# Interleaving the first attention blocks, an earlier expert softmax, and a Hankel read turned forward

## The edit

In the scan stage the loads of the expert logits and of sigma are issued ahead of the other batches' x, and the expert softmax runs before the first step sizes are taken. In the first unit the z of the other direction is projected and copied later, and the first shared decay no longer waits for it. The group norm's last SiLU moves from ahead of the attention blocks to behind block 6 of batch 0. The first four blocks of batch 0 run between its own scores and the projections of batch 1. The Hankel rows are 528 long in place of 514, and the convolution reads them with step +1 and writes its output columns backward.

```diff
@@ scan stage, SyncE: before load_x(1, B, x_in), was behind the attention weights
+                for j, name in enumerate(("log_weights", "gumbel")):
+                    sp.dma_start(e.logits[:, j, :], bass.AP(ins[name].tensor, 0, [[0, 128], [1, EXPERTS]])
+                                 ).then_inc(e.logits_in, 16)
+                sp.dma_start(e.sigma[:, :], bass.AP(ins["sigma"].tensor, 0, [[0, 128], [1, FILTERS]])
+                             ).then_inc(e.logits_in, 16)
@@ scan stage, TensorE
                             if s == Y_LAG:
...
+                                if first and i == 0:
+                                    pe.wait_ge(first_in[1], FIRST[1])
+                                    pe.wait_ge(w_conv_ready, 2)
+                                    scanned(u, WIDE_SHARED[0])
+                                    gate_in(v, j, bv)
@@ scan stage, ScalarE
-                            if first and i == 0 and s == 1:
-                                act.wait_ge(e.w_step, 2)
-                                nc.scalar.activation(e.w[:, 2, :], e.w[:, 0, :], ACT.Exp,
-                                                     bias=e.w[:, 1, 0:1]).then_inc(e.softmax_ready, 1)
                             if s == 0:
-                                take_z(v, j, first=first and i == 0)
-                                shared_decay_of(u, i, WIDE_SHARED[0], z_taken, v)
                                 if first and i == 0:
+                                    shared_decay_of(u, i, WIDE_SHARED[0], dtx_t_ready, 3)
                                     scale_drive(0, TURNED_STATES[0])
+                                else:
+                                    take_z(v, j)
+                                    shared_decay_of(u, i, WIDE_SHARED[0], z_taken, v)
...
+                                if first and i == 0:
+                                    scale_drive(u, 7)
+                                    take_z(v, j, first=True)
+                                    nc.scalar.activation(gate[0][:, :], gate[0][:, :], ACT.Silu).then_inc(gate_ready, 1)
@@ scan stage, VectorE
-                            if first and i == 0 and s in (0, 3):
-                                (expert_logits if s == 0 else expert_weights)(nc, dve, e)
...
+                expert_logits(nc, dve, e)
+                expert_weights(nc, dve, e)
                 dve.wait_ge(exp_ready, 1)
@@ attention stage, GpSimd
+                weigh_and_sum(nc, pool, e, 0, EXPERTS + 2)
+                rstd(2)
                 pool.wait_ge(g.act_ready, B)
                 nc.gpsimd.tensor_tensor(x1[:, (B - 1) * L:], g.mixed[:, :], x1[:, (B - 1) * L:], ALU.add).then_inc(g.x1_ready, 1)
-                weigh_and_sum(nc, pool, e, 0, EXPERTS + 2)
-                rstd(2)
@@ attention stage, TensorE
                 scores(0, 6, 8)
-                normed(1)
+                scores_t(0, 0)
+                scores_t(0, 1)
                 scores(0, 8, 10)
                 maxima(0, 2, rows=2, back=0)
+                normed(1)
+                attend(0, 0)
+                scores_t(0, 2)
                 scores(0, 10, 12)
+                attend(0, 1)
+                scores_t(0, 3)
                 queries(1)
-                scores_t(0, 0)
-                scores_t(0, 1)
+                maxima(0, 3, rows=3, back=0)
+                attend(0, 2)
+                scores_t(0, 4)
                 keys(1)
-                maxima(0, 3, rows=3, back=0)
-                for b in range(B):
+                attend(0, 3)
+                scores_t(0, 5)
+                values(1)
+                slot(0, begun=4)
+                for b in range(1, B):
                     slot(b)
@@ attention stage, ScalarE
+                        if b == 0 and n == 6:
+                            norm_silu(nc, act, g, B - 1)
+                            nc.scalar.preload_act_table_set("natural_log_exp_and_others")
...
                 norm_x(1)
+                exp(0, 0)
+                exp(0, 1)
+                row(0, 2)
                 take_normed(1, 0)
                 take_normed(1, 1)
-                norm_silu(nc, act, g, B - 1)
-                nc.scalar.preload_act_table_set("natural_log_exp_and_others")
-                row(0, 2)
+                exp(0, 2)
+                exp(0, 3)
                 take_q(1)
+                row(0, 3)
+                exp(0, 4)
+                take_k(1)
+                keep_low(1)
@@ expert stage
-    e.hankel = [sb(f"hankel_{i}", [128, 4, H + 2], F32R) for i in range(2)]
+    e.hankel = [sb(f"hankel_{i}", [128, 4, HANKEL_ROW], F32R) for i in range(2)]
...
-                            out = ps_conv[source][:, half, :, 2 * HEAD - n:]
+                            out = ps_conv[source][:, half, :, 2 * HEAD - n:][:, :, ::-1]
                             for term, (wp, dp) in enumerate(TERMS):
-                                rows = bass.AP(hankel, dp * row + H - 1 + first - lo,
-                                               [[4 * row, 128], [2 * row + shift, 2], [-1, n]])
+                                rows = bass.AP(hankel, dp * row + H + first - lo - n,
+                                               [[4 * row, 128], [2 * row + shift, 2], [1, n]])
```

More of the change, by code:

```diff
@@ L48 @@
 PADS = 640
+HANKEL_ROW = 528
 BLOCKS = 2
@@ L365, in _ @@
                 sp.dma_start(a.wv[:, :], ins["Wv"]).then_inc(a.weights_in, 16)
[L366 to L370, removed]
                 def store_rows(u, i):
@@ L623, in batch @@
                             if ahead:
[L624 to L628, removed]
+                                if s == 0 and not (first and i == 0):
+                                    if first:
                                         pe.wait_ge(x_in, X_LOADS)
@@ L892, in batch @@
                                     act.wait_ge(z_kept, 1)
-                                    nc.scalar.activation(gate[0][:, :], gate[0][:, :], ACT.Silu).then_inc(gate_ready, 1)
                                 if first or i == 1:
                                     skip_in(u, i)
+                                if first and i == 0:
+                                    scale_drive(u, 7)
+                                    take_z(v, j, first=True)
+                                    nc.scalar.activation(gate[0][:, :], gate[0][:, :], ACT.Silu).then_inc(gate_ready, 1)
                                 silu_gate(v, j)
@@ L906, in batch @@
                                 shared_decay_of(u, i, WIDE_SHARED[1], xc_ready, v + 1)
[L907 to L910, removed]
                             if s == 5:
-                                scale_drive(u, 7)
+                                if not (first and i == 0):
+                                    scale_drive(u, 7)
                                 decay_of(u, i, 7)
@@ L928, in batch @@
                                 take_dt(v, j)
+                                if first and i == 0:
+                                    act.wait_ge(consts, CONSTS)
+                                    nc.scalar.activation(a.ident_r[:, :], ident[:, :], ACT.Copy).then_inc(a.idents, 1)
+                                    nc.scalar.activation(a.ident_bf[:, :], ident[:, :], ACT.Copy).then_inc(a.idents, 1)
                             if s == 14:
@@ L942, in _ @@
                 nc.scalar.preload_act_table_set("natural_log_exp_and_others")
+                act.wait_ge(e.w_step, 2)
+                nc.scalar.activation(e.w[:, 2, :], e.w[:, 0, :], ACT.Exp,
+                                     bias=e.w[:, 1, 0:1]).then_inc(e.softmax_ready, 1)
                 take_low(0, 0)
@@ L1334, in turn_back, with slot @@
                     mm.then_inc(back_psum, 1)
-                def slot(b):
+                def slot(b, begun=0):
                     ahead, after = b + 1 < B, b + 2 < B
-                    for n in range(BLOCKS_T):
+                    for n in range(begun, BLOCKS_T):
                         if n + 2 < BLOCKS_T:
@@ L1349, in slot @@
                             values(b + 1)
-                        if after and n == 3:
+                        if after and n == (3 if b else 4):
                             tokens(b + 2)
@@ L1481, in slot @@
                         take_output(b - 1, 1)
[L1482 to L1486, removed]
+                        exp(b, 0)
+                        if ahead:
+                            take_k(b + 1)
+                        row(b, SPANS - 1)
+                    for n in range(0 if b else 4, BLOCKS_T):
                         if n == 4:
@@ L1682, in _ @@
                 maximum(0, 0)
+                center_x(1)
                 reduce(0, 2, 4)
                 maximum(0, 1)
-                center_x(1)
-                reduce(0, 4, 6)
                 spread_x(1)
-                reduce(0, 6, 8)
+                reduce(0, 4, 8)
                 maximum(0, 2)
                 norm_stats(nc, dve, g, B - 1)
-                reduce(0, 8, 10)
-                norm_scale(nc, dve, g, B - 1)
```

(5 more changed lines are left out.)

## What the kernel has to compute

```python
def layer0(x):                       # Mamba in both directions, group norm, SiLU, residual
    for direction in ("f", "b"):
        xp, z = split(xs @ W_in)
        xc = silu(xprev * conv_w[:, 0] + xp * conv_w[:, 1] + conv_b)
        dt = softplus(xc @ W_x[:, :R] @ W_dt + b_dt)
        h = exp(dt * A) * h + dt * xc * B_t            # a scan over 1024 steps, 16 states
        y = (einsum('bds,bs->bd', h, C_t) + D * xc) * silu(z)
        ys += y @ W_out
    return silu(groupnorm(ys) * gamma + beta) + x

def layer1(x):                       # layer norm, causal attention, residual
    return softmax(mask(q @ k.T * C ** -0.5)) @ v + x

def layer2(x):                       # layer norm, four experts of a spectral unit, residual
    w = softmax(log_weights + gumbel)                  # four numbers
    for i, frac in enumerate((1, 2, 4, 8)):
        xi = x[:, :T // frac]
        U_plus, U_minus = stu_conv(phi, xi)            # causal convolution with 16 filters
        out += w[i] * pad(U_plus * sigma**0.25 @ M_plus[i] + U_minus * sigma**0.25 @ M_minus[i] + ar(xi))
```

## The kernel as it stood

| | |
|---|---|
| median of 3 runs | 938.0 us (936.0 to 940.68) |
| the profiled execution, its own time | 934.62 us |
| its span in the profile | 932.8 us |
| TensorE (PE) matmul busy | 834.6 us, 89% |
| VectorE (DVE) busy | 684.4 us, 73% |
| ScalarE (ACT) busy | 589.0 us, 63% |
| GpSimd (POOL) busy | 538.5 us, 58% |
| convolution matmuls (L2053) in the chain that ended last | 24% of the span |
| mixing matmuls (L1922) in that chain | 7% of the span |

### Its profile

How to read it: one execution, slowest core, us unless ns; L and a number is a source line. 1 busy time by engine, 2 the same in 40 slices (tenths; PEclk the granted TensorE clock), 3 DMA queues, 4 the chain that set the end, 5 groups by cost and what they waited for, 6 DMA issues and landing times. The chain is left out here.

```text
span 932.8 us, 10940 instructions
## 1 busy us (share of the span) xinstructions
PE 834.6 (89%) x3234; PEld 509.9 (55%) x3234; DVE 684.4 (73%) x742; ACT 589.0 (63%) x937; POOL 538.5 (58%) x368
## 2 busy tenths in 40 slices
PE   4399898979998898975987999989999999999997
PEld 1244343434443443433334555557888888888886
DVE  1799899998999899998945555646566665565665
ACT  4677779877795788876515446556555554555554
POOL 4568888889998798896846954312222211212220
PEclk9689899999999899997987999999999999999999
DMA  7759788688859788694709700002243443242432
GB/s 173 278 184 317 272 273 316 260 312 293 298 199 365 253 282 306 234 354 168 267 0 152 147 1 1 1 1 84 97 135 101 125 126 100 91 132 93 135 103 78
DMA packets 72470, 165.67 MB, mean 178 GB/s; under 512 B 24194, under 2 KB 25236, under 8 KB 72420
## 3 DMA queue, kind: packets, MB, share of 16 engines
q1 hardware_dynamic: 72436, 165.27, 54.6%
HBM read 162.99 MB, written 2.26 MB: 177 GB/s over the span
## 5 line engine op out<-in xcount | busy, mean ns | idle before, releaser
L476 POOL TENSOR_TENSOR prod<-hidden,c_wide 128x1024 f32<-128x1024 f32 x128 | 300.5, 2359 | 62.1 <-DVE hidden L1017 53.2
L588 PE MATMUL ps_y<-prod,ident 128*128 128x512 f32 x512 | 246.9, 624 | 29.8 <-ACT ps_y L728 19.3
L1017 DVE TENSOR_TENSOR_SCAN hidden<-decay,ps_d 128x1024 f32<-128x1024 f32 x97 | 221.4, 2283 | 13.4 <-ACT decay L807 5.5
L2053 PE MATMUL ps_conv<-hankel,u_high 128*128 128x512 f32 (+1 forms) x768 | 215.3, 361 | 0.0
L588 PEld LDWEIGHTS ps_y<-prod,ident 128*128 128x128 f32 x512 | 96.5, 197 | 152.6 <-issue 121.4
L2053 PEld LDWEIGHTS ps_conv<-hankel,u_high 128*128 128x128 f32 x768 | 138.6, 189 | 25.5 <-DVE u_t L1916 0.2
L2053 PE MATMUL ps_conv<-hankel,u_low 128*128 128x512 f32 (+1 forms) x384 | 138.1, 360 | 0.0
L2170 DVE TENSOR_TENSOR stack<-ps_conv,stack 64x512 fp32r<-64x512 f32 x128 | 88.2, 689 | 62.1 <-ACT stack L2137 59.6
L1881 POOL CAST block_mix<-even 128x256 fp32r (+1 forms) x32 | 12.7, 396 | 208.7 <-PE sums L1922 208.7
L2170 DVE TENSOR_TENSOR qk<-ps_conv,qk 64x512 fp32r<-64x512 f32 x128 | 88.2, 689 | 50.2 <-ACT qk L2137 47.5
L2137 ACT ACTIVATE stack<-ps_conv 64x512 fp32r<-64x512 f32 x128 | 76.0, 594 | 74.3 <-PE ps_conv L2053 72.4
(11 more groups left out here) (285 smaller groups left out, 1197.9 us busy)
## 6 DMA issues: line engine op xcount, KB each, us to landing
c_wide<-bc_rows SPq DMA_DIRECT2D x128, 512.0 KB, 4.7
b_wide<-bc_rows SPq DMA_DIRECT2D x104, 512.0 KB, 5.5
hankel<-filters SPq DMA_DIRECT2D x32, 1026.0 KB, 5.3
plus<-in_M_phi_plus SPq DMA_DIRECT2D x2, 1024.0 KB, 12.7
minus<-in_M_phi_minus SPq DMA_DIRECT2D x2, 1024.0 KB, 17.5
x_pair<-in_x SPq DMA_DIRECT2D x2, 768.0 KB, 8.5
bc_rows<-mixed_and_low SPq DMA_DIRECT2D x8, 128.0 KB, 4.0
out<-plus SPq DMA_DIRECT2D x8, 128.0 KB, 3.6
```

The source lines that it names most:

```text
L476: nc.gpsimd.tensor_tensor(prod[k % PAIR][:, :], hidden[k % DEEP][:, :], c_wide[s % BC_DEEP][:, :], ALU.mult).then_inc(prod_ready, 1)
L588: mm = nc.tensor.matmul(out, ident[:, :], halves(prod[k % PAIR])[h], start=False, stop=True, skip_group_check=True)
L1017: nc.vector.tensor_tensor_scan(hidden[k % DEEP][:, order], left[:, order], right[:, order], 0.0, ALU.mult, ALU.add).then_inc(hidden_ready, 1)
L2053: mm = nc.tensor.matmul(out, pairs[q][wp][:, 2 * delta + source, :], rows, start=(delta == 0 and term == 0), stop=(delta == 2 * half + 1 a ...
```

## On the chip

The edit saved 1.2% of the run time.

The kernel after takes 927.71 us (median of 4 runs, 927.39 to 928.64) against 939.34 us of the kernel before on the same chip (4 runs, 936.0 to 942.69). The ratio is 0.9878 with a 95% interval of 0.9839 to 0.9916: 1.2% faster, some 11.5 us.

What follows compares the result with a forecast made beforehand. VectorE was taken to bound the scan stage's first unit and TensorE alone the last 31%, so time saved earlier reaches the end. The terms: 938 - 8 (scan) - 4 (attention) - 1 (expert) = 925 us, range 914 to 935.

Steps and rivals of the forecast that it cites:

- The first unit: Scan stage, VectorE bound: softmax operations moved into idle time and a decay some 3 us sooner; up to 10 us, 8 counted.
- The attention stage: Start of attention, 480 to 515 us: batch 0's blocks fill TensorE's waits; of 7.8 idle us and slow matmuls, 4 counted.
- The low clock: Follow-up theory, attention stage: new order leads TensorE into key and value projections at half clock, costing 2 to 5 us.
- The expert stage: 1152 convolution matmuls read forward and write backward; at 4 ns each 4 us at most, 1 us counted.
- The bound from the table of matmuls: Expert stage: 4 ns for each of 1152 convolution matmuls, so 4 us at most.
- The comparison with the mixing matmuls: Expert stage: backward read costs next to nothing, 400 ns against 396 for the mix, which reads forward.
- The way to the other side: Expert stage: reversed PSUM write 20 ns slower on each of 1152 matmuls loses 23 us, giving 949 us; chance of slower 0.06.

## Looking back

### Why the prediction was right

The forecast was 925 us, 13 us less than 938, with a range of 914 to 935; measured were 927.71 us, some 11.5 us less. The sum came out near, in part by luck: of its three terms (8 us from the scan stage, 4 from the attention stage, 1 from the expert stage) one had the wrong sign and the others were too small, and these errors offset each other. The main cause of the gain is the first unit of the scan stage: with the scan stage's part of the change alone the kernel took 0.9888 of the time before (0.9862 to 0.9913), 10.5 us less (medians 921.86 and 933.37 us).

**The first unit (8 us forecast).** The step was that VectorE is the bound there, that 7.2 us of small softmax operations leave it, that a scan stops waiting 3 us for a decay, and that up to 10 us are had. The copy of batch 0's output indeed begins 9.0 us earlier (146.11 in place of 155.15) with this part alone, and what is gained there reaches the end, as was said. Two things in the step were off. It missed twelve more small operations of the softmax behind the ones it counted; VectorE lost 9.4 us of them, not 7.2. And it counted the operations and the wait as if each were worth its own length, and they aren't. With the softmax alone moved, the kernel took 0.9986 of the time before (0.9962 to 1.0010), which is nothing: the wait for the decay at the third scan grew from 3.06 to 5.33 us, and one of 5.81 us appeared at a later scan. With only the z of the other direction moved behind the decay, it took 0.9946, 5.1 us less. In this unit two engines bounded the scans in parallel, and the time of one hid part of the other's: batch 0's output comes 1.2 us earlier with the first, 4.8 with the second and 9.0 with both.

The small operations had been dear for their size: scaling 128x4 elements by a scalar beside a GpSimd product took 2.17 us, and 0.23 us where GpSimd had nothing running. The sum of the logits took 2.14 us when it began 0.23 us after a GpSimd product of 2.35 us: its length is the rest of that product. The Trainium skill, "SBUF — State Buffer", section "Who interferes with whom", says that an instruction of VectorE in a two-port mode, or with two inputs from SBUF, and one of GpSimd that reads SBUF lock each other out for a whole instruction. By that rule the small operation waits for the product to end, and the trace agrees.

**The attention stage (4 us less forecast).** This step failed. It read 7.8 idle us of TensorE and a low granted clock at the start of the stage as room that earlier blocks would fill. With the attention part alone the kernel took 1.0039 of the time before (1.0017 to 1.0060), 3.6 us more. The blocks did fill the first waits (16.4 busy us in the first 20 of the stage). But what sets the length of the stage is the layer norm of batch 2. VectorE makes its variance, GpSimd raises it to the power -1/2 behind six expert sums, ScalarE scales the tokens, and TensorE transposes and projects them; from these transposes to the first convolution it takes 100.7 to 102.7 us in all 14 kernels. The transposes begin 48.9 us after the end of the scan stage in the kernel before, 51.6 with the attention part alone, and 53.0 in the kernel after. The power begins 45 to 47 us after that end in all kernels with six sums ahead of it, and filling TensorE's idle time ahead of such a date brings nothing.

The new order moved the chain back at several places. VectorE's centring waits for tokens that are turned one block later. GpSimd's sums, no longer preceded by the addition of the last norm, begin when their data land, 24.2 us after the end of the scan stage with the part alone and 25.2 in the kernel after, in place of 23.6. And ScalarE scales the tokens 2.1 and 2.3 us after the power has ended, where before it did so at once; the SiLU with its two table loads, which the forecast had named, lies in between. It is not shown to be the reason, for with the old order and no SiLU there the same gap was 2.1 us in one kernel, in which ScalarE waited for TensorE's row of maxima. How much of the 3.6 us each of these has is not measured.

The clearest evidence is one step: in a kernel whose blocks were already fast, the power was taken after four sums in place of six and nothing else changed. The transposes began 4.5 us sooner (45.5 in place of 50.0 us after the end of the scan stage), and the stage took 147.6 us in place of 152.3. By timing these two kernels can't be told apart (0.9850 and 0.9845 of the time before). With the power after four sums, the centring behind the first maxima, and the last row of maxima ahead of the queries, the attention part alone took 0.9968 of the time before (0.9939 to 0.9997); its sign turned round, with the interleaved order and the late SiLU in place. Even so the interleaving is not shown to be worth anything: the old order with the power after four sums took 918.37 us on the chip where the whole change with these three edits took 917.71.

The low clock was a rival explanation, and it is not what holds the power back. With the row of maxima moved, the granted clock was 0.50 from 506 to 516 us; with the centring moved as well, it was 1.00 or 0.66 over the same blocks. VectorE then had the variance 6.6 us sooner (39.8 in place of 46.4 us after the end of the scan stage), but the power on GpSimd began at nearly the same distance (46.2 and 46.5 us), and TensorE simply stood for 4.47 us. Once the power no longer waits for the sums, VectorE's date counts, and with it the clock: all three profiles with the centring moved had the clock mostly high, so how much these edits bring at the low clock is open.

**The expert stage (1 us forecast, 4 at most).** The mechanism was right, the size was not. 36 convolution matmuls take 7.03 us in place of 7.13, 32 times, so 3.2 us; the stage in the profiles is 3.7 us shorter. The bound from the table of matmuls, 4 ns of 400, was a better estimate than the share of it that was counted; on 1152 matmuls it is 4.6 us and not 4. The comparison with the mixing matmuls missed that part of the cost is the row of 514: with the length of the row alone changed, the 36 matmuls took 7.08 us, and the stage 294.9 us (296.9 before, 293.2 after).

**The way to the other side.** It was a slower backward PSUM write. It did not come: the 512-column convolution, written backward, has a mean of 396 ns, and the mix, written forward, 394. The Trainium skill says in "PSUM — Partial Sum Buffer", section "Specifications (TRN2)", that "any non-contiguous AP slows matmuls significantly". A run of neighbouring columns written backward does not fall under it by this trace.

By parts: -10.5, +3.6 and -2.4 us timed alone give -9.3, against -11.5 for the whole; with an uncertainty of 2 us or more on each and of 3.6 us on the whole, they agree.

### What to carry to other kernels

Idle time of the busiest engine is room only if what follows it isn't waiting for a date set elsewhere. So follow the chain of the next batch through every engine's queue, the quiet ones too, and look for a tiny operation behind long ones. Where two engines bound a stretch in parallel, removing work from one alone can show nothing, so try both together before dropping either. When a forecast is the sum of several terms, time each part alone even if the sum comes out, as errors can offset each other. Tiny elementwise operations of VectorE are best placed where GpSimd is idle.

### What the runs showed of the hardware

- An elementwise VectorE operation on 128x4 elements took 0.16 to 0.23 us while GpSimd rested. Begun 0.2 or 0.3 us after a GpSimd product of 2.35 us it took 2.08 to 2.17 us and ended with the product. A reduction of 128x4 elements, begun 0.1 us after such a product, took 0.16 us.
- The granted clock isn't fixed by the program's order. With the same order of matmuls and the same waits ahead of the keys (1.34 and 1.33 us), TensorE ran at 1.2 GHz for over 10 us in one kernel and mostly at 2.4 GHz in another. In the kernel after, its matmuls were slow from a wait of 1.90 us on, and the granted clock was 0.50 in each stretch of 5 us from 499 to 519 us, though TensorE was busy for 18.1 of these 20.
- 36 matmuls of 512 and 256 columns whose moving operand is read forward from rows of 528 elements, and whose output is written backward, take 7.03 us, 1.4% less than the 7.13 us of those that read backward from rows of 514 and write forward; about half of it is the row.
- From batch 0's output to the last one's the code is the same in all 14 kernels, and in one profile of each it took between 321.3 and 331.5 us; on one chip alone, 321.3 to 327.4. This drift is larger than most effects here, so single profiles are better compared stage by stage, from a common event.
